# Four graph layers on one core: GpSimd's gathers of layer 2 written out in a straight line, with their source numbers read in place

## The chip, the cores and the metric

The kernel runs on one core of a Trainium2 chip. The core has a matrix engine (PE; its weight loads are listed apart as PEld), a vector engine (DVE), a scalar engine (ACT), GpSimd (POOL) and a queue engine (SP) that issues transfers. The engines run by themselves and meet at semaphores. The metric is the device time of one execution in microseconds (us); lower is better. A comparison of two versions of this kernel can tell a difference of about 0.5% from none.

## What is computed

Four graph layers run one after another on 625 nodes with 512 features and 20000 edges sorted by target node. Each adds to its input and is followed by a layer norm. The change lies in the third, layer 2:

```
msg  = relu(x[src] + edge_attr @ W_e + b_e)          # 20000 x 512
aggr = segment_sum(msg, dst, num_segments=625)
h    = (1.0 + eps) * x + aggr
h    = silu(bn(h @ W1 + b1, g1, beta1))
h    = silu(bn(h @ W2 + b2, g2, beta2))
x    = layernorm(x + h)
```

Everything is float32. Layers 0, 1 and 3 are not touched.

## The kernel before

Layer 2 works on the edges in `CH = 160` chunks of `T = 125` edges; an edge is a partition. Four engines run over the chunks together, most of them in pairs (c, c+1), with the index `j = c % STEP`, `STEP = 8`, naming the buffer.

- **GpSimd** (`pool_l2`) fetches the source nodes' rows of `x + b_e` from device memory (`xb_rows`) into `x_src[:, j, :]`, one indirect DMA (a gather of 125 rows of 2 KB) for each chunk, L1189. There are eight such buffers. The gather of chunk c may start when DVE has used up chunk c-8, which it learns from the semaphore `msg_sum`. The function `done(c)` gives the count that stands for this: chunk number plus 1 plus a credit of 8. The loop body holds two steps of eight chunks. At the head of each step a copy, L1183, takes the eight columns of source numbers of that step out of `src_i` into the small tensor `src_now`, since the address of the numbers must be fixed in the loop body; GpSimd then waits for its own copy. Four gathers more (`AHEAD`) follow the loop; their rows are not used in the result.
- **DVE** (`dve_l2`) adds the gathered rows to the edge product in PSUM for two chunks at a time, 1024 columns (`message`, L1454), four chunks ahead of the sums. Before it does so it waits for the landing of both gathers (`src_in[j]`, 16 counts each). In every group of four chunks it also forms the low part of the rounded messages (`rest_of_message`, L1460, 1024 columns, both inputs in SBUF), the rest of the edge attributes (L1443) and the one-hot matrix of the targets (L1471). When one of the six target ranges (`NR = 6`) is complete, it adds the range from PSUM (`keep_range`, L1479).
- **ACT** (`act_l2`) applies the relu (L1391), rounds attributes (L1380) and copies the turned attributes out of PSUM (L1385).
- **PE** (`pe_l2`) multiplies the attributes with the split `W_e` (L1234, L1235), turns the next attributes (L1227), and sums the messages into the target range by one-hot matmuls (L1248, L1250, L1252). In five of the six ranges two small matmuls, L1280, carry over what the range before left.
- **SP** (`sync_l2`) loads the attributes two chunks at a time (L1148), after it has stored `x + b_e` (L1156) and copied x into the rows `x_rows` (L1160).

On each engine the order is that of the code. The numbers `src_i`, shape 128 x 160, were put in place at the very start of the kernel and nothing writes them afterwards. Nothing else reads `src_now`, `pool_tick` or `src_taken`.

Of the kernel before, what the change touches and what calls it, by code (L numbers as in the profile page):

```python
# [9 lines left out]
I32 = mybir.dt.int32  # L10
# [4 lines left out]
ds = bass.ds  # L15

P = 128
# [8 lines left out]
CH = E // T  # L26
TC = CH // NT
HC = CH // 2
STEP = 8
# [13 lines left out]
AHEAD = 4  # L43
# [18 lines left out]
def done(c):  # L62

    return c + 1 + CREDIT
# [65 lines left out]
def program(nc, x, src, dst, edge_attr, edge_type, edge_weight, p0, p1, p2, p3, out):  # L130

    with ExitStack() as ctx:
        def sem(name):
            return ctx.enter_context(nc.semaphore(name))
# [8 lines left out]
        def up(n):  # L143

            return n + (-n) % 8

        def place(name, shape, dt=F32, at=None, words=None):

            size = 1
            for n in shape[1:]:  # L150
                size *= n
            if at is None:
                at = last[0]
                last[0] += up(size if words is None else words)
            return nc.alloc_sbuf_tensor_at(name, shape, dt, offset=base_bytes + 4 * at)
# [21 lines left out]
        has_in = place("has_in", [P, NT])  # L177
        dst_c = place("dst_c", [P, CH])
        src_i = place("src_i", [P, CH], I32)
        src_now = place("src_now", [P, 2, STEP], I32)  # L180
        ones_row = place("ones_row", [1, P])
        outside = place("outside", [P, 4])
        PS = ctx.enter_context(nc.psum_tensor("PS", [P, 8, 512], F32))
# [206 lines left out]
        xb_stored = sem("xb_stored")  # L390
        rows_in = [sem(f"rows_in{n}") for n in range(STEP // 2)]
        src_in = [sem(f"src_in{n}") for n in range(STEP)]
        pool_tick = sem("pool_tick")
        w_e_in = sem("w_e_in")
        w_e_ready = sem("w_e_ready")
        attr_hi = sem("attr_hi")
# [5 lines left out]
        msg_sum = sem("msg_sum")  # L402
# [54 lines left out]
        any_hot = sem("any_hot")  # L457
        any_added = sem("any_added")
        any_psum = sem("any_psum")
        src_taken = sem("src_taken")  # L460
        w_part = sem("w_part")

        block = ctx.enter_context(nc.Block())
# [710 lines left out]
        def pool_l2(pool):  # L1174
            g = nc.gpsimd
            pool.wait_ge(x_ready, 1)
            g.memset(x_rows[96:P, :, :], 0.0).then_inc(x_rows_clear, 1)
            pool.wait_ge(x_rows_clear, 1)
            pool.wait_ge(xb_stored, 16 * NT)

            def take(step, half):
                pool.wait_ge(msg_sum, done(step * STEP - STEP - 1))
                g.tensor_copy(src_now[:, half, :], src_i[:, ds(step * STEP, STEP)]).then_inc(src_taken, 1)  # L1183
                pool.wait_ge(src_taken, step + 1)

            def gather(c, j, half):
                pool.wait_ge(msg_sum, done(c - STEP))
                pool.sem_inc(pool_tick, 1)
                g.indirect_dma_start(out=x_src[:, j, :], out_offset=None, in_=xb_rows,  # L1189
                                     in_offset=bass.IndirectOffsetOnAxis(  # L1190
                                         ap=src_now[:, half, j:j + 1], axis=0)
                                     ).then_inc(src_in[j], 16)

            with pool.Fori(0, CH // STEP // 2) as two:
                for half in range(2):
                    take(two * 2 + half, half)
                    for j in range(STEP):
                        gather(two * 2 * STEP + half * STEP + j, j, half)
            for j in range(AHEAD):
                gather(CH + j, j, 1)  # L1200

        def pool_l3(pool):

# [728 lines left out]
        @block.gpsimd  # L1932
        def _(pool):
            pool_front(pool)
            pool_count(pool)
            pool_l0(pool)
            pool_l2(pool)
            pool_l3(pool)
# [91 lines left out]
```

## Time and profile before

| | us |
|---|---|
| median of 3 runs | 1524.4 |
| lowest and highest of them | 1520.75, 1528.13 |
| the profiled execution, its own time | 1522.36 |
| span of the profiled execution | 1520.5 |
| PE busy | 1332.2 (88%) |
| DVE busy | 801.4 (53%) |
| ACT busy | 523.2 (34%) |
| GpSimd busy | 219.7 (14%) |

All views below are of that one profiled execution, and their times count from the start of its span. The chunk loop of layer 2 runs in it from about 686 to 952 us. A row of a timeline gives the start, the duration, the engine, the line of the kernel, the operation, and in brackets the idle time of the engine before it with what ended that idle time. "issue" stands there when the profile shows nothing that was waited for.

### The profile page before, as it was taken

How to read it: one execution, taken by the hardware profiler on the slowest of the kernel's cores; microseconds unless marked ns; L12 is line 12 of the kernel's file. 1: busy time of each engine (PE TensorE's matmuls, PEld its weight loads, DVE VectorE, ACT ScalarE, POOL GpSimd, SP SyncE). 2: the span in 40 equal slices, each digit the busy share in tenths (PEclk: the TensorE clock that was granted, in tenths of full speed). 3: DMA queues.
4: the chain of work that ended last, by engine and by line, in shares of the span. 5: the costliest groups of instructions: out<-in, count | busy, mean ns of one | idle time of the engine just before them, and what ended most of it. 6: DMA issues, size and time to landing. Idle time of an engine off the chain costs nothing. (4 is left out here: it accounts for less than half of the span.)

```text
span 1520.5 us, 19259 instructions
## 1 busy us (share of the span) xinstructions
PE 1332.2 (88%) x6454; PEld 977.8 (64%) x6454; DVE 801.4 (53%) x1309; ACT 523.2 (34%) x1014; POOL 219.7 (14%) x240
## 2 busy tenths in 40 slices
PE   4799999999999999742999989985989999899692
PEld 3588778788788878621555555764648875588551
DVE  4899243533444345451877777214447634576414
ACT  1233322322222222101554545334327623375200
POOL 0212100000000000003777777000000000000000
PEclk9899989999999999765999999997999979999797
DMA  3000012010110100414677767012410106001000
GB/s 111 30 2 1 1 35 70 34 68 35 67 36 34 69 34 20 154 44 122 190 199 196 197 190 203 6 56 89 105 66 1 56 1 157 0 1 56 0 1 34
DMA packets 49445, 105.45 MB, mean 69 GB/s; under 512 B 27824, under 2 KB 27952, under 8 KB 44891
## 3 DMA queue, kind: packets, MB, share of 16 engines
q1 hardware_dynamic: 36251, 61.44, 13.0%
q0 software_dynamic: 13120, 43.00, 9.7%
q8 instruction: 49, 0.80, 0.2%
q14 instruction: 25, 0.20, 0.0%
HBM read 92.90 MB, written 2.56 MB: 63 GB/s over the span
## 5 line engine op out<-in xcount | busy, mean ns | idle before, releaser
L1189 POOL DMA_INDIRECT arena<-x_plus_b_e,src_now x164 | 176.0, 1073 | 81.8 <-issue 40.1
L889 DVE TENSOR_TENSOR h_tmp<-PS,b_row 125x512 f32<-125x512 f32 x80 | 55.2, 692 | 172.8 <-PE PS L574 172.7
L574 PE MATMUL PS<-mat_hi,x_hi 128*125 128x512 f32 x340 | 137.4, 404 | 7.6 <-DVE mat_lo L868 4.2
L574 PE MATMUL PS<-mat_lo,x_hi 128*125 128x512 f32 x340 | 136.2, 400 | 0.0
L574 PE MATMUL PS<-mat_hi,x_lo 128*125 128x512 f32 x340 | 135.9, 400 | 0.0
L1234 PE MATMUL PS<-w_e_hi,attr_t 128*125 128x512 f32 x160 | 84.3, 527 | 37.6 <-ACT attr_t L1385 37.1
L1454 DVE TENSOR_TENSOR arena<-PS,arena 125x1024 f32<-125x1024 f32 x80 | 97.6, 1221 | 29.4 <-DMA arena<-x_plus_b_e,src_now 24.6
L627 PE MATMUL PS<-keyed,hot_src 125*128 125x286 bf16 (+21 forms) x1215 | 112.8, 245 | 0.0
L627 PEld LDWEIGHTS PS<-keyed,hot_src 125*128 125x128 bf16 x1215 | 95.0, 98 | 19.9 <-issue 1.1
L1781 ACT ACTIVATE xT<-xT,arena 125x625 f32<-125x625 f32 x80 | 65.5, 818 | 75.3 <-DVE arena L1877 75.3
L1877 DVE CUSTOM_DVE_ANT_0 xT<-PS,pairs 125x625 f32<-125x625 f32 x80 | 64.7, 809 | 41.3 <-PE PS L1680 34.0
L1248 PE MATMUL PS<-arena,hot_dst 125*128 125x512 f32 (+1 forms) x160 | 80.0, 622 | 1.8 <-DVE hot_dst L1471 1.0
L574 PEld LDWEIGHTS PS<-mat_hi,x_hi 128*125 128x125 f32 x340 | 64.5, 190 | 24.2 <-DVE x_lo L919 4.2
L728 PE MATMUL PS<-h_lo_in,here 125*125 125x512 f32 x200 | 79.2, 396 | 0.0
L728 PE MATMUL PS<-h_lo_out,turned 125*125 125x512 f32 x200 | 79.1, 396 | 0.0
L728 PE MATMUL PS<-h_hi_in,here 125*125 125x512 f32 x200 | 79.0, 395 | 0.0
L728 PE MATMUL PS<-h_hi_out,turned 125*125 125x512 f32 x200 | 78.9, 395 | 0.0
L574 PEld LDWEIGHTS PS<-mat_hi,x_lo 128*125 128x125 f32 x340 | 64.4, 189 | 16.8
L574 PEld LDWEIGHTS PS<-mat_lo,x_hi 128*125 128x125 f32 x340 | 64.4, 189 | 15.9
L1391 ACT ACTIVATE arena<-arena 125x1024 f32<-125x1024 f32 x41 | 43.5, 1061 | 88.9 <-DVE arena L1454 85.5
L1234 PEld LDWEIGHTS PS<-w_e_hi,attr_t 128*125 128x125 f32 x160 | 30.6, 191 | 66.6 <-ACT attr_t L1385 55.4
L1460 DVE SCALAR_TENSOR_TENSOR msg_lo<-arena,msg_hi 125x1024 fp32r<-125x1024 f32 x40 | 49.1, 1228 | 42.9 <-issue 37.1
(231 smaller groups left out, 2600.2 us busy)
## 6 DMA issues: line engine op xcount, KB each, us to landing
xT<-in_L_W_rel SPq DMA_DIRECT2D x16, 1024.0 KB, 5.0
annex<-in_L_W SPq DMA_DIRECT2D x3, 2048.0 KB, 12.0
xT<-in_edge_attr SPq DMA_DIRECT2D x85, 62.5 KB
b_row<-in_L_b_rel SPq DMA_DIRECT2D x16, 250.0 KB
arena<-x_plus_b_e,src_now POOLq DMA_INDIRECT x164, 4.0
xN<-in_x SPq DMA_DIRECT2D x2, 1250.0 KB
annex<-in_L_Wq SPq DMA_DIRECT2D x2, 1024.0 KB, 8.6
annex<-in_L_Wk SPq DMA_DIRECT2D x2, 1024.0 KB, 10.0
```

The lines of the kernel that those rows point to most:

```text
L574: mm = nc.tensor.matmul(PS[0:T, bank, :], a[:, at:at + T], b[:, k, :], start=(k == 0 and n == 0), stop=(k == KD - 1 and n == 2))
L627: mm = nc.tensor.matmul(PS[:, use % BANKS, (a - lo) * COEF:(z - lo) * COEF], hot_src[:, c % RING, st, :], keyed[:, c % RING, a - base:z - ...
L728: mm = t_.matmul(PS[0:T, t, :], edges, part[:, k, :], start=False, stop=(k == NT - 1 and part is h_lo[side]), skip_group_check=True)
L889: v.tensor_tensor(h_tmp[:, t % 3, :], PS[0:T, bank_of(side, t), :], b_rows[1 - side][:, :], ALU.add).then_inc(biased, 1)
L1189: g.indirect_dma_start(out=x_src[:, j, :], out_offset=None, in_=xb_rows, in_offset=bass.IndirectOffsetOnAxis(ap=src_now[:, half, j:j + 1], ...
L1234: t_.matmul(PS[0:T, edge_bank(j), :], attr_t[:, j, 0:T], w_e_hi[:, :], start=True, stop=False)
L1248: return t_.matmul(PS[0:n, bank, :], hot_dst2[0:T, slot, 0:n].bitcast(F32), msg[0:T, half, :], start=first, stop=final, skip_group_check=True)
L1391: nc.scalar.activation((msg_hi[0:T, :, :] if j % 4 else msg[0:T, :, :]), msg_in[0:T, j % 4:j % 4 + 2, :], ACT.Relu).then_inc(msg_ready, 2)
L1454: v.tensor_tensor(msg_in[0:T, j % 4:j % 4 + 2, :], PS[0:T, bank:bank + 2, :], x_src[0:T, j:j + 2, :], ALU.add).then_inc(msg_sum, 2)
L1460: v.scalar_tensor_tensor(out=msg_lo[0:T, :, :], in0=msg_in[0:T, j % 4:j % 4 + 2, :], scalar=0.0, in1=msg_hi[0:T, :, :].bitcast(F32), op0=A ...
L1781: nc.scalar.activation(probs[:, n % 2, :], scores[:, n % 2, :], ACT.Exp, bias=top[:, n % 4:n % 4 + 1], scale=-1.0, accum_out=denom[:, n % ...
L1877: v.tensor_tensor_reduce(out=scores[:, n % 2, :], in0=two_banks(0, T), in1=pairs_t[:, n % NT, :], scale=-float(HD) ** -0.5, scalar=-3 * FA ...
```

## The change

The loop on GpSimd is written out: 164 gathers stand one behind another. Each waits on `msg_sum` with a constant, where a register held the value before. Each reads its source numbers straight from its column of `src_i`. The 20 copies into `src_now`, their waits, the register arithmetic, the 164 increments of `pool_tick` and the loop's branch are gone. The count, order, size and target buffers of the gathers are the same, and so is the value that each waits for. No other engine's instructions change.

```diff
@@ -177,7 +177,6 @@
         src_i = place("src_i", [P, CH], I32)
-        src_now = place("src_now", [P, 2, STEP], I32)
         ones_row = place("ones_row", [1, P])
@@ -1178,26 +1175,12 @@
             pool.wait_ge(xb_stored, 16 * NT)
 
-            def take(step, half):
-                pool.wait_ge(msg_sum, done(step * STEP - STEP - 1))
-                g.tensor_copy(src_now[:, half, :], src_i[:, ds(step * STEP, STEP)]).then_inc(src_taken, 1)
-                pool.wait_ge(src_taken, step + 1)
-
-            def gather(c, j, half):
+            for c in range(CH + AHEAD):
+                j = c % STEP
                 pool.wait_ge(msg_sum, done(c - STEP))
-                pool.sem_inc(pool_tick, 1)
                 g.indirect_dma_start(out=x_src[:, j, :], out_offset=None, in_=xb_rows,
-                                     in_offset=bass.IndirectOffsetOnAxis(
-                                         ap=src_now[:, half, j:j + 1], axis=0)
+                                     in_offset=bass.IndirectOffsetOnAxis(ap=src_i[:, c % CH:c % CH + 1], axis=0)
                                      ).then_inc(src_in[j], 16)
-
-            with pool.Fori(0, CH // STEP // 2) as two:
-                for half in range(2):
-                    take(two * 2 + half, half)
-                    for j in range(STEP):
-                        gather(two * 2 * STEP + half * STEP + j, j, half)
-            for j in range(AHEAD):
-                gather(CH + j, j, 1)
```

On GpSimd, at the seam between the two steps of the loop body (`arena` is the tensor that holds `x_src`, `x_plus_b_e` is `xb_rows`), this stood before:

```order
L1189 DMA arena<-x_plus_b_e,src_now 128x512 [waits msg_sum]
L1187 REGISTER_ALU
L1189 DMA arena<-x_plus_b_e,src_now 128x512 [waits msg_sum]
L1182 REGISTER_ALU
L1183 ISA [waits msg_sum]
L1183 COPY src_now<-src_i 128x8
L1184 REGISTER_ALU
L1187 REGISTER_ALU [waits src_taken]
L1189 DMA arena<-x_plus_b_e,src_now 128x512 [waits msg_sum]
L1187 REGISTER_ALU
L1189 DMA arena<-x_plus_b_e,src_now 128x512 [waits msg_sum]
```

On GpSimd, from the last work of layer 1 to the first of layer 3, the whole of layer 2 now reads:

```order
L547 MEMSET pairs 125x3125 [waits tallied]
L1174 MEMSET arena 32x3072 [waits x_ready]
L1181 DMA arena<-x_plus_b_e,src_i 128x512 [waits msg_sum,xb_stored,x_rows_clear]
L1181 DMA arena<-x_plus_b_e,src_i 128x512 [waits msg_sum] x163
L1190 MEMSET k_hi_even 128x1 [waits z_psum]
```

The copy, the register work and the wait for the copy are gone from between the gathers, and with them the loop's branch; one gather follows another, each behind its own wait on `msg_sum`.

On DVE, which waits for the gathers and releases them, four chunks of the loop read alike in both kernels but for line numbers; this is before:

```order
L1460 SCALAR_TENSOR_TENSOR msg_lo<-arena,msg_hi 125x1024 [waits agg_psum,msg_ready]
L1454 TENSOR_TENSOR arena<-PS,arena 125x1024 [waits src_in1,src_in0,msg_ready,edge_psum]
L1443 TENSOR_TENSOR attr_105<-xT,attr_105 125x2x64 [waits attr_hi]
L1471 TENSOR_TENSOR hot_dst_102<-node_f,dst_c 125x512 [waits agg_psum]
L1454 TENSOR_TENSOR arena<-PS,arena 125x1024 [waits src_in3,msg_ready,src_in2,msg_split,edge_psum]
L1443 TENSOR_TENSOR attr_105<-xT,attr_105 125x2x64 [waits attr_hi]
```

Nothing moved here: L1454 waits for two gathers (`src_in`) each time, and L1460 stands just ahead of the first of the two.

## Rows read from the trace of the kernel before

**Rows 1.** Busy time by stretch of the chunk loop: us of each engine, clock, DMA

```profile
core 0: us, PE busy (x) PEld busy (x) DVE busy (x) ACT busy (x) POOL busy (x), PEclk, DMA share, GB/s
725.00:753.00 28.00, 27.33 (x103) 15.98 (x101) 22.67 (x32) 15.15 (x30) 21.02 (x21) 1.00 0.69 196
865.00:893.00 28.00, 24.19 (x89) 13.67 (x87) 21.21 (x28) 12.39 (x25) 19.32 (x22) 1.00 0.70 195
```

**Rows 2.** Groups on GpSimd, 721 to 949 us: busy, mean ns, idle before by releaser

```profile
L1189 POOL DMA_INDIRECT arena<-x_plus_b_e,src_now x152 | 164.4, 1082 | 76.6 <-issue 37.1 <-DVE arena L1454 24.7 <-POOL src_now L1183 14.8
L1183 POOL COPY src_now<-src_i 128x8 int32 x18 | 5.4, 302 | 0.1
```

**Rows 3.** DVE's L1454 from 760 to 950 us: what ended the idle time before it

```profile
L1454 DVE TENSOR_TENSOR arena<-PS,arena x63: 1211/1220/1227, 761.1 to 946.3; 125x1024 f32<-125x1024 f32 x63
...
  ACT arena L1391: 3.6, 7
  DMA arena<-x_plus_b_e,src_now: 3.6, 9
```

**Rows 4.** DVE's L1460 over the whole run: ns min/median/max, first and last start

```profile
L1460 DVE SCALAR_TENSOR_TENSOR msg_lo<-arena,msg_hi x40: 1224/1226/1284, 718.2 to 948.8; 125x1024 fp32r<-125x1024 f32 x40
```

**Rows 5.** Timeline of DVE, one group of chunks early and the first change of range

```profile
735.00 1.23 DVE L1460 SCALAR_TENSOR_TENSOR msg_lo<-arena,msg_hi 125x1024 fp32r<-125x1024 f32 x1 [1.12 <-issue]
736.15 1.22 DVE L1454 TENSOR_TENSOR arena<-PS,arena 125x1024 f32<-125x1024 f32 x1
...
757.35 1.23 DVE L1460 SCALAR_TENSOR_TENSOR msg_lo<-arena,msg_hi 125x1024 fp32r<-125x1024 f32 x1 [1.11 <-issue]
...
760.42 0.74 DVE L1479 SCALAR_TENSOR_TENSOR arena<-arena,annex,PS 128x512 f32<-128x512 f32 x1
...
763.53 1.23 DVE L1460 SCALAR_TENSOR_TENSOR msg_lo<-arena,msg_hi 125x1024 fp32r<-125x1024 f32 x1 [1.03 <-issue]
...
769.93 1.23 DVE L1460 SCALAR_TENSOR_TENSOR msg_lo<-arena,msg_hi 125x1024 fp32r<-125x1024 f32 x1 [1.81 <-ACT msg_hi L1391]
...
878.46 1.23 DVE L1454 TENSOR_TENSOR arena<-PS,arena 125x1024 f32<-125x1024 f32 x1 [0.37 <-DMA arena<-x_plus_b_e,src_now]
```

**Rows 6.** Timeline of GpSimd, two stretches around a copy and one pause

```profile
728.38 0.95 POOL L1189 DMA_INDIRECT arena<-x_plus_b_e,src_now  x1 [0.30 <-DVE arena L1454]
...
735.57 1.47 POOL L1189 DMA_INDIRECT arena<-x_plus_b_e,src_now  x1 [0.30 <-issue]
737.35 1.03 POOL L1189 DMA_INDIRECT arena<-x_plus_b_e,src_now  x1 [0.30 <-issue]
738.38 0.20 POOL L1183 COPY src_now<-src_i 128x8 int32 x1
739.45 0.97 POOL L1189 DMA_INDIRECT arena<-x_plus_b_e,src_now  x1 [0.86 <-DVE arena L1454]
...
798.79 1.17 POOL L1183 COPY src_now<-src_i 128x8 int32 x1
...
874.95 0.95 POOL L1189 DMA_INDIRECT arena<-x_plus_b_e,src_now  x1 [2.06 <-issue]
```

**Rows 7.** Gathers from 721 to 950 us: ns min/median/max, then us from issue to landing

```profile
L1189 POOL DMA_INDIRECT arena<-x_plus_b_e,src_now x152: 940/948/1900, 721.3 to 948.2; - x152
...
DMA to landing us min/median/max: 3.3/4.0/5.3
```

**Rows 8.** Timeline of all engines, the start of layer 2's loop

```profile
675.66 22.82 SPq L1160 DMA_DIRECT2D arena<-xN  x10
...
685.49 0.19 POOL L1183 COPY src_now<-src_i 128x8 int32 x1 [50.38 <-DMA x_plus_b_e<-arena]
686.64 1.15 POOL L1189 DMA_INDIRECT arena<-x_plus_b_e,src_now  x1 [0.96 <-POOL src_now L1183]
...
701.75 0.94 POOL L1189 DMA_INDIRECT arena<-x_plus_b_e,src_now  x1 [0.30 <-issue]
712.67 0.30 ACT L1380 CAST attr<-xT 125x128 fp32r<-125x128 f32 x1 [36.85 <-DMA xT<-in_edge_attr]
...
713.29 0.79 PE L1234 MATMUL PS<-w_e_hi,attr_t 128*125 128x512 f32 x1 [33.93 <-ACT attr_t L1385]
```

More of the change, by code:

```diff
@@ L392, in program @@
         src_in = [sem(f"src_in{n}") for n in range(STEP)]
-        pool_tick = sem("pool_tick")
         w_e_in = sem("w_e_in")
@@ L459, in program @@
         any_psum = sem("any_psum")
-        src_taken = sem("src_taken")
         w_part = sem("w_part")
```

## The prediction

> **What bounds the kernel now.** The table of engines puts PE first with 88%, but the change touches only GpSimd in layer 2, so the question is who ends each wait there. I read the busy times by stretch first, then the groups of GpSimd, then what DVE waited for, and last the timelines of the two.
>
> Early in the loop, from 725 to 753 us, PE is busy 27.33 of 28 us: it sets the pace. From 865 to 893 us it is busy only 24.19 [rows 1]. GpSimd looks light in the page, yet inside the loop it holds 164.4 us of gathers and 5.4 us of copies in some 228 us, and most of what lies between is "issue" and the wait behind its own copy, not a wait for DVE [rows 2]: after the start GpSimd never rests. DVE's addition L1454, from 760 us on, is held 9 times until a gather lands [rows 3]. One row shows it closely: the gather that starts at 874.95 lands at the earliest 3.3 us later, 878.25, and L1454 starts at 878.46 [rows 5 to 7]. Early it is otherwise: the gather at 728.38 is that of chunk 17, counted from the first; it lands about 4.0 us on, at 732.4, and the L1454 that adds chunks 16 and 17 begins at 736.15, so 3.8 us are to spare [rows 5 to 7].
>
> So the loop has two phases. L1460 comes once in every four chunks and serves as a clock. From 718.2 to 757.35 it beats seven times, 39.15 / 7 = 5.59 us each [rows 4, 5]: the pace of PE, DVE and ACT with the gathers ahead. From 757.35 to 948.8 there are 32 beats in 191.5 us, 5.98 us each [rows 4, 5]: GpSimd's pace, with the changes of range among them.
>
> **What the change removes, and its price.** Between two gathers lie 0.30 us. Around a copy there are 0.20 us of copy and 0.86 of waiting [rows 6], so the copy costs 0.20 + 0.86 - 0.30 = 0.76 us in every eight gathers. By the groups it is a little more, since some copies are long (one 1.17 us [rows 6]): 5.4 + 14.8 - 17 x 0.30 = 15.1 us from 721 to 949 us [rows 2]. Register work, `pool_tick` and the branch run on GpSimd's sequencer beside a gather that is under way: the gap is 0.30 us with them. They cost nothing now, and I count nothing for them; the constants' bound is the gap itself, between 0 and 0.30 us a gather, which I take at 0 because the gap looks the same whatever stands in it.
>
> The 15.1 us are no gain in time, for the other engines can use them only until their own pace binds again. Could GpSimd keep that pace? Four gathers take 4 x (0.95 + 0.30) = 5.0 us. On top comes a stall: a gather that starts while L1460 runs ends late. The one at 735.57, inside the L1460 of 735.00 to 736.15 (where L1454 follows), takes 1.47 us, and the next takes 1.03 [rows 5, 6]; the longest takes 1.90 [rows 7]. The end is always near L1460's end plus 0.9 us. That makes a lock between the two: after the stalled gather three more start 1.78, 3.1 and 4.35 us later, and the fifth at 5.6 us, which is where the next L1460 runs, and it again stalls until that one ends. GpSimd thus makes four gathers per beat as long as a beat is between 5.1 and 6.2 us, and loses no ground. The copy is what broke this: every eighth gather came 0.76 us late.
>
> The Trainium skill, "SBUF — State Buffer", section "Who interferes with whom", says that a DVE instruction with two SBUF inputs and a GpSimd instruction that reads SBUF exclude each other, and that the one issued first keeps the ports to its end. The trace agrees for L1460, by the 1.47 us above. By the same rule L1471 (0.69 us, two SBUF inputs) would hold gathers too; that is weighed as a rival below, since no gather of the copied rows starts inside it.
>
> So in the new kernel the whole loop should go at the early pace. From 757.35 on: 32 x 5.59 = 178.9 us. A change of range adds real work: L1479 on DVE (0.74 us) and the carry on PE. The first one took two beats of 6.18 and 6.40 us, so (6.18 + 6.40) - 2 x 5.59 = 1.40 us [rows 5]; there are five within these beats, 7.0 us. Sum 185.9 against 191.5: **5.6 us gained**.
>
> The bounds. Upper: if GpSimd's own lag had already been part of that first change of range, its true price is nearer 0.74 us for L1479 alone, and 5 x 0.66 = 3.3 us more are gained, 8.9 in all. Lower: if the early pace of seven beats has no such reserve later, only the waits that name the gathers go, 3.6 us [rows 3], and of the lag another bit is hidden; I take 3. A pause of 2.06 us with nothing to explain it [rows 6] can recur in a straight stream too, but with 2 to 3.8 us to spare it stays hidden; if the reserve is gone it costs its 1.8 us once.
>
> **The start.** The first copy stood between the store of `x + b_e` and the first gather: 685.49 to 686.64, 1.15 us [rows 8], of which some 0.4 us of dispatch stay. Twelve gathers start by 701.75 and then wait for credit, while ACT waits 36.85 us for attributes which SP could issue only after its ten copies into `x_rows`, and PE starts at 713.29 behind that [rows 8]. The gathers share the DMA engines with those transfers. Coming 0.7 us sooner, they leave 0.7 us sooner; the total of bytes is the same. I take 0.4 us of gain, between a gain of 1.5 and a loss of 1.5, since the order in which the transfers interleave isn't to be read off.
>
> Behind the loop nothing changes: the work that follows hangs on PE's last sums.
>
> **Sum.** 5.6 + 0.4 = 6.0 us. The profiled execution took 1522.36 us, 2.0 below the median of 1524.4; from its own time that gives 1516.4, from the median 1518.4. I forecast 1518.4 us.
>
> **The rivals.**
>
> - *GpSimd stays the bound.* If every DVE instruction with two SBUF inputs held a gather, L1471's 0.69 us would be added to L1460's stall: 5.0 + 0.57 + 0.69 = 6.26 us a beat, above the 5.98 of now. The gain is then 0 to 2 us, 1522 to 1524. For it: the lock can settle at another phase than the early one. Against: the early beats, with gathers running without rest from 721 us, show 5.59 us with eight gathers in each two of them. By the skill's rule on L1471 this is the outcome; the gathers of the rows step around it.
> - *A larger gain.* PE's waits go altogether: in the weak stretch it lacks 27.33 - 24.19 = 3.1 us in 28 [rows 1]. The 191.5 us hold between six and seven such stretches, and were half of them that weak, 3.3 x 3.1 = 10.3 us would come back, and with 1.5 at the start 11.8: 1512.6. Against it: 865 to 893 holds the long pause and is the worst stretch.
> - *Slower, by dearer gathers.* The numbers are read from a column of a 128 x 160 tensor in place of a 128 x 16 one. If that or the constant wait made a gather dearer by d, eight would take 2 x 5.6 + 8d, unhidden. The gain is gone at d = 0.1 us, and at d = 0.15 us the loop's 19 steps lose 19 x 8 x 0.05 = 7.6 us more: 1532. For it speaks nothing; each of the 128 partitions gives one number in both kernels.
> - *Not what it says.* That the stream is straight is seen in the order of instructions, so the copies are gone for certain; that they matter is the open part, and is the first rival.
>
> **How the numbers follow.** Forecast, gain 3 to 9 us: 0.62. GpSimd still the bound, 0 to 3 us: 0.17. Larger gain, over 9 us: 0.15. Slower through gathers or a crowded start: 0.06. What a measurement of this kernel can tell from no change is about 0.5%, 7.6 us, above my forecast of 6.0. Faster than that bound: all of the larger case and 0.10 of the forecast's upper end, 0.25. Slower than it: 0.05. Same: 0.70. The range takes the forecast's own (1515.4 to 1521.4), the case without gain at 1524.4 and most of the larger one at 1512.6: 1512 to 1524.5.
>
> **What would show it.** In the new profile L1454 should be held by no gather after the start; L1460 should beat at 5.6 us from end to end, but for ten beats of about 6.2 and 6.4 at the changes of range; every fourth gather should take about 1.47 us and the rest 0.95 to 1.03; GpSimd should now wait for DVE or stand locked to L1460. The loop's last L1460, at 948.8 now, should start near 942.8. I am wrong if gathers still end DVE's waits (the lock fails), if a beat is longer than 5.6 us without them (the early pace was no true pace), or if a gather of its own takes more than 1.03 us outside L1460.

## The result, and the profile after

| | before | after |
|---|---|---|
| median of 17 runs each, taken in turn | 1520.75 | 1511.47 |
| lowest and highest | 1511.20, 1530.80 | 1504.17, 1517.71 |
| profiled execution, its own time | 1522.36 | 1517.71 |
| its span | 1520.5 | 1515.9 |
| first to last start of the low-part addition | 230.63 | 222.42 |

The changed kernel takes 0.9939 of the time before, interval 0.9917 to 0.9961: 9.3 us less by the medians. The forecast was 1518.4 with a range down to 1512.0; the time fell 0.5 us under the range.

The line numbers moved. What was L1189 (gather) is L1181 now, L1454 is L1437, L1460 is L1443, L1471 is L1454, L1479 is L1462. Below, "the beat" is the distance from one low-part addition to the next (L1460 before, L1443 after; 40 of them, one per four chunks), and "the loop" is the distance from the first to the last.

By stretch, against [rows 1]; the columns are the same:

```profile
core 0: us, PE busy (x) PEld busy (x) DVE busy (x) ACT busy (x) POOL busy (x), PEclk, DMA share, GB/s
725.00:753.00 28.00, 27.36 (x102) 15.82 (x100) 22.67 (x33) 15.14 (x30) 21.87 (x20) 1.00 0.74 206
865.00:893.00 28.00, 26.32 (x97) 15.13 (x96) 22.95 (x31) 14.15 (x29) 21.95 (x20) 1.00 0.72 203
```

The early stretch is as it was. The late one, where PE was busy for 24.19 us, now has 26.32: 2.1 of the missing 3.1 us are back.

The groups on GpSimd from 719 to 950 us, against [rows 2]: busy, mean ns of one, idle before by releaser.

```profile
L1181 POOL DMA_INDIRECT arena<-x_plus_b_e,src_i x152 | 169.8, 1117 | 67.3 <-issue 41.4 <-DVE arena L1437 25.9
```

The copies are gone, but the gathers did not get shorter: 1117 ns in the mean where they took 1082. GpSimd is not faster at its gathers. It only stops falling behind. Of the 25.9 us that it waits for DVE, 19.5 lie before the gather at 719.61, at the start; of the 24.7 in [rows 2] it was 18.7. Beyond the ordinary gaps of 0.30 us only 1.9 us of waiting for DVE are left in the loop.

DVE's additions, first L1437 from 760 to 950 us with what ended the idle time before it, against [rows 3], and then L1443 over the run, against [rows 4]:

```profile
L1437 DVE TENSOR_TENSOR arena<-PS,arena x63: 1211/1219/1225, 759.9 to 936.9; 125x1024 f32<-125x1024 f32 x63
...
  issue: 2.0, 3
```

```profile
L1443 DVE SCALAR_TENSOR_TENSOR msg_lo<-arena,msg_hi x40: 1224/1226/1262, 717.0 to 939.4; 125x1024 fp32r<-125x1024 f32 x40
```

The line "DMA arena" with its 3.6 us in 9 waits has gone, and so has ACT's with 3.6 in 7. The loop runs from 716.98 to 939.40. Before, it ran from 718.20 to 948.83. Its beats, on DVE, at the stretch of [rows 5]:

```profile
756.19 1.23 DVE L1443 SCALAR_TENSOR_TENSOR msg_lo<-arena,msg_hi 125x1024 fp32r<-125x1024 f32 x1 [1.12 <-issue]
...
759.27 0.74 DVE L1462 SCALAR_TENSOR_TENSOR arena<-arena,annex,PS 128x512 f32<-128x512 f32 x1
...
762.37 1.23 DVE L1443 SCALAR_TENSOR_TENSOR msg_lo<-arena,msg_hi 125x1024 fp32r<-125x1024 f32 x1 [1.03 <-issue]
...
768.77 1.23 DVE L1443 SCALAR_TENSOR_TENSOR msg_lo<-arena,msg_hi 125x1024 fp32r<-125x1024 f32 x1 [1.90 <-ACT msg_hi L1374]
...
796.64 1.23 DVE L1443 SCALAR_TENSOR_TENSOR msg_lo<-arena,msg_hi 125x1024 fp32r<-125x1024 f32 x1 [0.38 <-issue]
...
802.25 1.23 DVE L1443 SCALAR_TENSOR_TENSOR msg_lo<-arena,msg_hi 125x1024 fp32r<-125x1024 f32 x1 [1.12 <-issue]
```

The first change of range still takes 6.18 and 6.40 us. After it the beats are 5.52 and 5.61 in turn, 5.57 in the mean, and only five more are long: 6.33, 6.28, 6.18 with 6.32, and 6.27. So the last 32 beats hold 183.2 us where they held 191.5: **8.3 us gained**. The first seven are the same in both kernels, 39.2.

GpSimd beside it; the brackets hold the idle time before a gather, as in [rows 6]:

```profile
762.46 1.96 POOL L1181 DMA_INDIRECT arena<-x_plus_b_e,src_i  x1 [0.30 <-issue]
764.72 1.03 POOL L1181 DMA_INDIRECT arena<-x_plus_b_e,src_i  x1 [0.30 <-issue]
766.06 0.95 POOL L1181 DMA_INDIRECT arena<-x_plus_b_e,src_i  x1 [0.30 <-issue]
767.31 0.95 POOL L1181 DMA_INDIRECT arena<-x_plus_b_e,src_i  x1 [0.30 <-issue]
...
771.40 1.35 POOL L1181 DMA_INDIRECT arena<-x_plus_b_e,src_i  x1 [0.58 <-DVE arena L1437]
```

The gather at 762.46 starts inside the L1443 of 762.37 and takes 1.96 us; three more follow at once. The one at 771.40 had to wait for DVE: GpSimd is ahead.

The start of the loop, all engines, against [rows 8]:

```profile
674.97 23.81 SPq L1157 DMA_DIRECT2D arena<-xN  x10
...
685.27 1.12 POOL L1181 DMA_INDIRECT arena<-x_plus_b_e,src_i  x1 [50.66 <-DMA x_plus_b_e<-arena]
...
711.50 0.30 ACT L1363 CAST attr<-xT 125x128 fp32r<-125x128 f32 x1 [36.37 <-DMA xT<-in_edge_attr]
712.12 0.79 PE L1217 MATMUL PS<-w_e_hi,attr_t 128*125 128x512 f32 x1 [33.53 <-ACT attr_t L1368]
```

SP's ten copies begin 0.69 us sooner than before, which is not the change's doing. PE begins 1.17 sooner. So the start looks about 0.5 us shorter: from the first of SP's copies to PE's start it is 37.63 us before and 37.15 after. Kernels with the same start differ by nearly as much: run 3 below starts as before does and shows 37.53, run 9 starts as the changed kernel does and shows 37.49. So these profiles do not show how much of the 0.5 us is the change's.

With the first beat the loop gained 8.2 us, so the profile shows 8.2 + 0.5 = 8.7, near the 9.3 of the medians, yet its span is only 4.6 shorter. The rest went after the loop. Both kernels do the same work there. By the windows of before, then of after:

```profile
949.00:1520.00 571.00, 493.06 (x2191) 357.03 (x2189) 267.00 (x508) 221.48 (x420) 0.76 (x10) 0.92 0.14 42
```

```profile
940.00:1515.00 575.00, 494.71 (x2190) 359.40 (x2188) 266.41 (x508) 221.22 (x419) 0.61 (x9) 0.91 0.14 41
```

TensorE's granted clock is 0.92 in the one and 0.91 in the other. From the last low-part addition to the end, before took 571.7 us with 94 of them at the 1.2 GHz level, after 576.5 with 104 (added up from windows of 4 us). In the experiments below the same unchanged tail took 567.0 to 578.2 us, and by and large the longer it took, the more of it lay at that level: 77 and 79 us of it in the two shortest, 104 and 111 in the two longest. It varies from execution to execution. A profile's span can't judge a gain of some 9 us here.

The loop can judge it, if its first beat is left out. The clock is still below its full level in that beat, and differently so from profile to profile, while in the 200 us behind it the profiles that were read so show 1.00. The first beat and what follows in the changed kernel, by window:

```profile
717.00:722.70 5.70, 5.52 (x20) 3.32 (x19) 4.56 (x6) 2.66 (x5) 2.48 (x3) 0.82 0.21 54
722.70:922.70 200.00, 193.21 (x711) 111.67 (x711) 161.12 (x219) 106.24 (x211) 155.88 (x141) 1.00 0.73 206
```

and the first beat of run 1 below, 6.50 us long with the clock at 0.71:

```profile
710.50:717.00 6.50, 6.50 (x21) 4.08 (x20) 4.58 (x7) 2.78 (x6) 3.23 (x3) 0.71 0.28 66
```

So for each run "38 beats" is given beside the loop: its length without the first beat. It is 225.0 us before (230.63 - 5.61) and 216.7 after (222.42 - 5.73), again 8.3 apart.

### The profile page after: what moved, and what is told of

It reads as the page before. It is cut to its first block, busy times and chain, and to the rows that moved or that the text cites. A ratio compares the mean times of both kernels' runs of the same rounds, so it can differ in the third digit from the quotient of the medians.

```text
span 1515.9 us, 18834 instructions
## 1 busy us (share of the span) xinstructions
PE 1331.9 (88%) x6454; PEld 981.3 (65%) x6454; DVE 799.3 (53%) x1309; ACT 522.9 (34%) x1014; POOL 219.5 (14%) x220
## 4 chain that ended last, share of the span: by engine, by line
PE 83%; DVE 7%; issue 3%; ACT 2%; DMA 2%; SPq 2%; DVEq 0%; ACTq 0%; PEldq 0%
PE PS L571 15%; PE PS L725 12%; PE PS L624 7%; PE PS L1637 5%; PE PS L1649 5%; PE PS L1231 4%; PE PS L1663 4%; PE PS L1687 4%; PE PS L1673 3%; PE PS L1217 3%; PE PS L1344 2%; PE PS L1720 2%; PE PS L1727 2%; PE PS L1334 2%; PE PS L1218 2%
## 5 line engine op out<-in xcount | busy, mean ns | idle before, releaser
L1181 POOL DMA_INDIRECT arena<-x_plus_b_e,src_i x164 | 181.3, 1105 | 121.3 <-DMA x_plus_b_e<-arena 50.7
L1437 DVE TENSOR_TENSOR arena<-PS,arena 125x1024 f32<-125x1024 f32 x80 | 97.5, 1219 | 21.7 <-DMA arena<-x_plus_b_e,src_i 19.6
L1443 DVE SCALAR_TENSOR_TENSOR msg_lo<-arena,msg_hi 125x1024 fp32r<-125x1024 f32 x40 | 49.1, 1227 | 43.1 <-issue 38.4
```

What stands on the lines that cost most here:

```text
L1437: v.tensor_tensor(msg_in[0:T, j % 4:j % 4 + 2, :], PS[0:T, bank:bank + 2, :], x_src[0:T, j:j + 2, :], ALU.add).then_inc(msg_sum, 2)
```

## The experiments

The theory that the prediction left: the copy costs GpSimd 0.76 us in every eight gathers, this breaks the lock between gathers and L1460, and without it PE, DVE and ACT set the pace. Open were what in the 0.76 us costs, whether the lock is needed, and whether loop and constants matter by themselves.

**1. The straight stream, with the copies put back** (without `pool_tick`).

```diff
             for c in range(CH + AHEAD):
                 j = c % STEP
+                half = c // STEP % 2 if c < CH else 1
+                if j == 0 and c < CH:
+                    step = c // STEP
+                    pool.wait_ge(msg_sum, done(step * STEP - STEP - 1))
+                    g.tensor_copy(src_now[:, half, :], src_i[:, step * STEP:step * STEP + STEP]).then_inc(src_taken, 1)
+                    pool.wait_ge(src_taken, step + 1)
                 pool.wait_ge(msg_sum, done(c - STEP))
```

> The straight line of 164 gathers with constant waits, but with the 20 copies of source numbers and the waits behind them as before. My theory: the copy with its wait (0.76 us in eight gathers) is all that made GpSimd slow, so this runs as the kernel before: from the first to the last L1460 about 230 us (230.6 before, 222.4 in the changed kernel), waits of DVE for gathers, ratio 0.998 to 1.002. Rival: the loop, its register waits and its branch cost as much as the copies: then some 226 us and ratio near 0.997, and if they cost it all, 222 us and 0.994.

Measured: 0.9932 of before, interval 0.9905 to 0.9960; the loop takes 223.10 us, its 38 beats 216.6. With all 20 copies back, nothing of the gain is lost. The theory that the copy is the cost fell here. GpSimd's timeline in this kernel, around one copy:

```profile
730.47 1.03 POOL L1189 DMA_INDIRECT arena<-x_plus_b_e,src_now  x1 [0.30 <-issue]
731.51 0.19 POOL L1186 COPY src_now<-src_i 128x8 int32<-128x8 int32 x1
731.98 0.97 POOL L1189 DMA_INDIRECT arena<-x_plus_b_e,src_now  x1 [0.27 <-POOL src_now L1186]
```

The copy is as long as before, but 0.27 us follow it, not 0.86. From one gather's end to the next one's start it is usually 0.47 us, where before it was 1.07: 0.17 more than an ordinary gap. At four of the 19 copies behind the first it is 0.6 to 1.07.

**2. The old loop, with the copy half a step early.** The registers, `pool_tick` and the branch stay.

```diff
+            g.tensor_copy(src_now[:, 0, :], src_i[:, 0:STEP]).then_inc(src_taken, 1)
+            with pool.Fori(0, CH // STEP // SLOTS) as four:
+                for slot in range(SLOTS):
+                    pool.wait_ge(src_taken, four * SLOTS + slot + 1)
                     for j in range(STEP):
-                        gather(two * 2 * STEP + half * STEP + j, j, half)
+                        gather(four * SLOTS * STEP + slot * STEP + j, j, slot)
+                        if j == 3:
+                            g.tensor_copy(src_now[:, (slot + 1) % SLOTS, :],
+                                          src_i[:, ds(four * SLOTS * STEP + (slot + 1) * STEP, STEP)]
+                                          ).then_inc(src_taken, 1)
```

> The loop with register waits stays; each copy is made half a step ahead into one of four small buffers, so that no gather waits for the copy just before it. My theory: what costs is the dispatch behind the copy (0.86 us), not the 0.20 us of the copy; this is then as fast as the changed kernel, 222 to 223.5 us from the first to the last L1460, ratio 0.992 to 0.996. Rival (loop and registers count): 226 us or more, no gain over 0.997.

Measured: 0.9928, interval 0.9904 to 0.9952; loop 222.80 us, 38 beats 216.6. A loop with registers, 164 increments and copies is as fast as the straight stream. Around a copy the distance is 0.37 us, 0.07 more than ordinary:

```profile
736.40 1.03 POOL L1184 DMA_INDIRECT arena<-x_plus_b_e,src_now  x1 [0.30 <-issue]
737.43 0.20 POOL L1197 COPY src_now<-src_i 128x8 int32 x1
737.79 0.97 POOL L1184 DMA_INDIRECT arena<-x_plus_b_e,src_now  x1 [0.16 <-issue]
```

What costs is thus not the loop, but what happens when a gather stands right behind a wait for the copy. Run 1 has that order too and loses nothing, so something else must come to it; run 8 looks for it.

**3. Before, with L1460 reading one input from SBUF.** The low part of the messages then gets other values; the instructions and their sizes are the same.

```diff
-                v.scalar_tensor_tensor(out=msg_lo[0:T, :, :], in0=msg_in[0:T, j % 4:j % 4 + 2, :], scalar=0.0,
+                v.scalar_tensor_tensor(out=msg_lo[0:T, :, :], in0=PS[0:T, 0:1, 256:257].broadcast_to([T, 2, D]), scalar=0.0,
```

> The kernel before with one edit on DVE: L1460 reads its first input, a single repeated number, from PSUM in place of the sum in SBUF, so it has one input in SBUF and not two; msg_lo then holds other values. My theory: the copies alone would fit (8 x 1.25 + 0.76 = 10.8 us in two beats of 5.57), and only together with the stall of gathers that start inside L1460 do they exceed the beat. Then no gather takes over 1.1 us, DVE waits for none after the start, and the loop takes 222 to 223 us with the copies in it. Rival, that the copy alone makes GpSimd the bound: 230 us as before.

Measured: 0.9922, interval 0.9888 to 0.9955; loop 222.32 us, 38 beats 216.7, with GpSimd's code as it was.

```profile
L1189 POOL DMA_INDIRECT arena<-x_plus_b_e,src_now x152: 941/947/1015, 720.6 to 935.6; - x152
...
  POOL src_now L1183: 13.0, 15
```

```profile
L1460 DVE SCALAR_TENSOR_TENSOR msg_lo<-PS,msg_hi x40: 1223/1224/1226, 717.5 to 939.8; 125x1024 fp32r<-125x1024 f32 x40
```

From 720 to 950 us no gather takes over 1.015 us now, where 1.90 was the longest [rows 7], while GpSimd still waits 13.0 us behind its copies. L1460 itself is as long as ever. The hold of L1460 on the gathers is real, and a distance of this size around the copy harms only together with it.

**4 and 5. A filler on GpSimd in place of the copy**, in the changed kernel: 128 x 384, then 128 x 900 numbers set to zero ahead of each eighth gather.

```diff
+                if j == 0 and c < CH:
+                    if c:
+                        pool.wait_ge(filled, c // STEP)
+                    g.memset(filler[:, 0:384], 0.0).then_inc(filled, 1)
                 pool.wait_ge(msg_sum, done(c - STEP))
```

> The changed kernel with one memset of 128 x 384 on GpSimd ahead of every eighth gather: some 0.45 us more in eight gathers. Reckoned as a rule of the two engines by the rows (a gather every 1.25 us; one that starts in the first 1.1 us of L1460 ends 0.91 us after L1460; a beat of 5.57 us), eight gathers take two beats, 11.1 us, for any extra up to 0.6 us, and then jump to 11.8 to 12.1. So here no loss: 222.3 to 223.5 us from the first to the last L1460, ratio 0.992 to 0.996, no wait of DVE for a gather in the loop. Rival, that each delay costs in proportion (what a memory of the prices 0.76 and 0.37 would give): 226 us or more.

> As the run with 384 columns, but 128 x 900: some 0.85 us more in eight gathers, above the jump at 0.6 to 0.65 us. My theory: eight gathers take 12.0 to 12.15 us, DVE waits for gathers again from about 40 us into the loop, and the first to the last L1460 take 229 to 233 us though the stream is straight, waits are constants and nothing is copied; ratio 0.998 to 1.003. Rival, that the loop's register waits are what made the kernel before slow: 223 us, since they are not here.

Measured, 384: 0.9942, interval 0.9919 to 0.9966; loop 222.81, 38 beats 216.6; the distance around the filler is 0.60 us, 0.30 more than ordinary, and it costs nothing. Measured, 900: 0.9975, interval 0.9944 to 1.0007; loop 232.53 in the profiled execution, 38 beats 226.1. GpSimd and then DVE's L1443 (L1449 there) with a wait of its L1437 (L1443 there):

```profile
730.73 1.03 POOL L1187 DMA_INDIRECT arena<-x_plus_b_e,src_i  x1 [0.30 <-issue]
731.76 0.86 POOL L1185 MEMSET filler<- 128x900 f32 x1
732.78 0.95 POOL L1187 DMA_INDIRECT arena<-x_plus_b_e,src_i  x1 [0.16 <-DVE arena L1443]
734.04 1.91 POOL L1187 DMA_INDIRECT arena<-x_plus_b_e,src_i  x1 [0.30 <-issue]
```

```profile
L1449 DVE SCALAR_TENSOR_TENSOR msg_lo<-arena,msg_hi x40: 1224/1226/1266, 710.8 to 943.3; 125x1024 fp32r<-125x1024 f32 x40
...
  DMA arena<-x_plus_b_e,src_i: 25.4, 9
```

Here the distance is 1.03 us, 0.73 more than ordinary, about the copy's old one. The next gathers meet the addition badly, one takes 1.91, and DVE waits for rows again: of the 25.4 us in 9 waits, 19.7 in two lie at the start, where the kernel before has two such waits as well, and 5.7 us in seven in the loop. A delay of this size is enough, whatever makes it. By the medians, though, this kernel loses 5.0 us against the small filler (1515.55 against 1510.53), not the 9.5 that its profile shows in the 38 beats. Its profiled execution took 1523.28, 7.7 above its own median, so the loss may differ between executions near the edge; one profile can't show that.

**6. A filler of 128 x 700**, for the shape of the curve between them.

> The changed kernel with a memset of 128 x 700 ahead of every eighth gather: the gap there is 0.86 us by the two widths run (0.60 with 384, 1.03 with 900 columns), 0.56 us more than 0.30. The lock reckoned puts the jump at 0.62. So no loss: 222.3 to 223.8 us. If the cost rose in proportion between 0.30 (222.8) and 0.73 (232.5), it would be 228.5.

Measured: 0.9953, interval 0.9931 to 0.9975; loop 224.80, 38 beats 218.3: 1.7 us are lost. The extra is 0.56 us. The beats are those of the changed kernel but for two, 6.41 and 6.20 us, where it has 5.52 and 5.53; they hold 1.6 of the 1.7. The loss begins a little sooner and less sharply than was reckoned, and the loop is 1 us above the range expected.

**7. The large filler with one SBUF input in L1443**, both edits from above together.

> The run with the memset of 128 x 900 (232.5 us), with L1460 reading its first input from PSUM, a repeated single number, so that msg_lo holds other values. If the lock between gather and L1460 is what turns 0.73 us into a loss of 10, it goes: 222 to 223 us and no gather over 1.2 us. If 0.73 us by itself is too much for GpSimd, it stays at 230 or more.

Measured: 0.9904, interval 0.9872 to 0.9936; loop 222.08, 38 beats 216.5. The fillers stand there and their distance is 1.02 to 1.03 us as before, but nothing is lost:

```profile
736.70 0.87 POOL L1185 MEMSET filler<- 128x900 f32 x1
```

```profile
L1449 DVE SCALAR_TENSOR_TENSOR msg_lo<-PS,msg_hi x40: 1223/1225/1226, 717.8 to 939.8; 125x1024 fp32r<-125x1024 f32 x40
```

With run 3 this settles it from the other side: the delay needs the hold of L1443 (L1449 here) to do harm. One expectation missed. Gathers over 1.2 us are left, up to 1.41: 26 of them begin inside the comparison of the targets (L1460 here, `hot_dst`), which still has two inputs in SBUF, and they take 8.8 us more than 0.95 each in all.

```profile
772.02 1.36 POOL L1187 DMA_INDIRECT arena<-x_plus_b_e,src_i  x1 [0.34 <-DVE arena L1443]
```

The loop absorbs this hold together with the fillers; it did not absorb that of L1443 together with them.

**8. Run 1, and the increment of `pool_tick` back.** One line more than in a kernel that had the whole gain:

```diff
                 pool.wait_ge(msg_sum, done(c - STEP))
+                pool.sem_inc(pool_tick, 1)
                 g.indirect_dma_start(out=x_src[:, j, :], out_offset=None, in_=xb_rows,
```

> The straight line with constant waits and the 20 copies, and now also with the increment of pool_tick between the wait and each gather, as before. Without the increment the gap between two gathers around a copy was 0.47 us, in the kernel before 1.07. My theory now: the increment is an instruction of its own, it takes the waits, and GpSimd's sequencer begins with the gather behind it only when the copy is over; so the gap is 1.0 to 1.1 us, over the jump at 0.92, and the loop takes 229 to 232 us from the first to the last L1460. Rival, that the register arithmetic of the waits is what stands in the way: the gap stays at 0.5 and the loop at 223.

Measured: 1.0000, interval 0.9973 to 1.0027; loop 231.81, 38 beats 225.2. The gain is gone. In its trace GpSimd around one copy reads:

```profile
738.33 1.03 POOL L1191 DMA_INDIRECT arena<-x_plus_b_e,src_now  x1 [0.30 <-issue]
739.35 0.21 POOL L1187 COPY src_now<-src_i 128x8 int32<-128x8 int32 x1
740.37 0.97 POOL L1191 DMA_INDIRECT arena<-x_plus_b_e,src_now  x1 [0.81 <-DVE arena L1447]
741.64 1.91 POOL L1191 DMA_INDIRECT arena<-x_plus_b_e,src_now  x1 [0.30 <-issue]
```

and the groups, the gather with who ended its waits, then the low-part addition:

```profile
L1191 POOL DMA_INDIRECT arena<-x_plus_b_e,src_now x164: 942/950/1957, 686.0 to 949.3; - x164
...
  POOL src_now L1187: 13.1, 16
...
L1453 DVE SCALAR_TENSOR_TENSOR msg_lo<-arena,msg_hi x40: 1224/1226/1227, 718.3 to 950.1; 125x1024 fp32r<-125x1024 f32 x40
```

The gather at 740.37 starts 0.81 us behind the copy, where it was 0.27 in run 1; typical distances from gather to gather are 1.01 and 0.47. So the increment makes 0.54 us of a delay that appears only behind the copy; between ordinary gathers the gap stays 0.30. What differs in the code is that the wait for the copy and the wait for `msg_sum` now come ahead of an instruction of their own, and the gather's instruction comes behind that. That the gather then needs 0.54 us from its own dispatch to its start, which otherwise passes while a gather is under way, is my reading; no row shows the dispatch. Taking `pool_tick` alone out of the old loop was not tried, so that 0.54 us is its price in the straight stream.

**9. The changed kernel without the carry** (L1280 before), to price a change of range. Nodes at the five borders between ranges lack what the carry brings.

```diff
-                if nth == CARRY_AFTER and r > 0:
-                    carry(r)
```

> The changed kernel without the ten small matmuls L1280 that carry a range's overhang into the next; the sums of edges near a range's border are then missing. Prices the changes of range, which I had put at 1.40 us each, 7.0 in all, where the changed kernel shows 4.8. My theory: the carry is the beat of about 6.3 us in five of seven long beats (0.7 us each), and the two beats of 6.18 are L1479's; without it 222.4 falls by 3.0 to 3.6 us to about 219. Rival, that L1479 on DVE is the price and the carry hides: under 1 us gained.

Measured: 0.9904, interval 0.9870 to 0.9938; loop 219.30; the 38 beats are 212.8, 3.9 us less than with it. Only two long beats are left besides the first of the loop, both of 6.19 us, both at an L1462 (`keep_range`). At the other three changes of range among the 38 beats `keep_range` costs nothing; the beats in which it falls are 5.53, 5.61 and 5.48. By the ratios this kernel is 5.3 us below the changed one, with intervals of about 5 us on each, so the times don't speak against 3.9.

**10. Attributes first.** The start still waits 33.5 us on PE for attributes behind SP's ten copies. The loads of the first step go ahead of the copies here, and DVE waits for the copies only where it first needs them.

```diff
+            for pair in range(STEP // 2):
+                sp.wait_ge(attr_lo, done(2 * pair + 1))
+                load_pair(pair, STEP * T + 2 * pair * T)
             sp.wait_ge(x_rows_clear, 1)
...
-            with sp.Fori(0, CH // STEP - 1) as before:
-                step = before + 1
+            with sp.Fori(0, CH // STEP - 2) as before:
+                step = before + 2
...
+                if r == 0:
+                    dve.wait_ge(x_rows_in, 16 * len(PIECES))
...
-            dve.wait_ge(x_rows_in, 16 * len(PIECES))
```

> The changed kernel, with the attribute loads of the second step issued by SP ahead of the ten copies into x_rows, and DVE's wait for x_rows moved to the first range that it closes. Tests what the start of the loop hangs on. My theory: PE starts the loop at 712 because these loads are queued behind x_rows; it now starts at 697 to 701, when the first gathers have landed, and the kernel is 10 to 13 us faster than the changed one, ratio to before 0.985 to 0.988. Rival: the gathers' crowd on the DMA engines is what delays the start, so that whichever goes first the loop starts after 708, and it gains under 4 us.

Measured: 0.9833, interval 0.9791 to 0.9875, median 1498.41 of four executions between 1492.31 and 1511.22; loop 227.75. The first low-part addition now starts 704.24 - 684.90 = 19.3 us after the first gather, where it was 716.98 - 685.27 = 31.7. A part is given back: the third beat is 11.02 us, since ACT then waits for the next step's attributes, which now stand behind the copies:

```profile
720.09 0.30 ACT L1366 CAST attr<-xT 125x128 fp32r<-125x128 f32 x1 [4.77 <-DMA xT<-in_edge_attr]
```

**11 and 12. The ten copies in three parts**, three, four and three, each behind the loads of one more step; the second run is the same kernel again.

```diff
+            load_step(1)
             sp.wait_ge(x_rows_clear, 1)
-            for r, a, z in PIECES:
+            for n, (r, a, z) in enumerate(PIECES):
+                if n in (3, 7):
+                    load_step(2 + n // 5)
```

> The run with the attributes first, with the ten copies into x_rows spread: three behind the loads of step 1, four behind those of step 2, three behind those of step 3. In the run before, the third beat took 11.0 us, because the loads of step 2 again stood behind the copies. My theory: that beat is 5.6 us now, the first L1460 starts at 702 to 705 and the last at 925 to 928, 4 to 6 us sooner than with the attributes first only; ratio to before 0.978 to 0.982. Rival: the copies only move, and another beat takes the loss: 930 or later.

> The same kernel as the one with the copies into x_rows spread, timed in more rounds, since that one had four executions only (0.9859, interval 0.9807 to 0.991) and its interval overlaps with that of the changed kernel (0.9917 to 0.9961) nearly. From the traces, 11.3 us less than the changed kernel from the first gather to the last L1460, and the changed kernel is 0.9939: I expect 0.984 to 0.989, with an interval that ends below 0.9917.

Measured: 0.9859, interval 0.9807 to 0.9910, then 0.9838, interval 0.9804 to 0.9872; medians 1497.80 and 1498.38. From the first gather to the last low-part addition it takes 242.8 and 245.9 us, against 247.1 in run 10, 254.1 in the changed kernel and 262.2 before. The long beat of 11.02 is spread (7.01 and 6.76 us in the one, 6.77 and 9.06 in the other), but the medians don't tell this version from run 10. What was expected of run 11, a ratio of 0.978 to 0.982 and no long beat left, did not come; its rival, that the loss moves to other beats, did in part. All three beat before by 22 to 24 us by the medians of their rounds. Against the changed kernel the medians show about 13 us, the stretch from the first gather to the last low-part addition 7.0, 11.3 and 8.2: the sign is sure, the size is not.

What the loop shows, in one table; each row is one profiled execution. "Extra" is the usual distance around the copy or filler, less the ordinary gap of 0.30 us.

| kernel | L1460's SBUF inputs | extra, us | loop, us | its 38 beats |
|---|---|---|---|---|
| changed kernel | 2 | 0 | 222.4 | 216.7 |
| 2, copy half a step early | 2 | 0.07 | 222.8 | 216.6 |
| 1, copies, no tick | 2 | 0.17 | 223.1 | 216.6 |
| 4, filler 384 | 2 | 0.30 | 222.8 | 216.6 |
| 6, filler 700 | 2 | 0.56 | 224.8 | 218.3 |
| 8, copies and tick | 2 | 0.71 | 231.8 | 225.2 |
| 5, filler 900 | 2 | 0.73 | 232.5 | 226.1 |
| before | 2 | 0.76 | 230.6 | 225.0 |
| 3, before | 1 | 0.76 | 222.3 | 216.7 |
| 7, filler 900 | 1 | 0.73 | 222.1 | 216.5 |

## Why the prediction was right or wrong

**Where the gain comes from: right.** The loop was in two phases, and the second, GpSimd's, is gone. L1437 is held by no gather after the start, and the beats run at the early pace to the end. The early pace was a true pace: 5.57 us from 762 to 939 us where no range changes.

**The lock: right, and shown.** In the new profile 30 gathers that start inside L1443 take 1.29 to 1.96 us, and each ends 0.81 to 0.84 us behind the end of L1443. I had expected 1.47 us for every fourth; eight take 1.95 or 1.96. Runs 3 and 7 take L1443's second SBUF input away and the hold with it. The holds also give way: the mean gather takes 1105 ns in the changed kernel and 1088 with the filler of 384, so a gather that comes later into L1443 is held for less. As I read it, this is how GpSimd, with only 1.9 us of true waiting for DVE, can carry a delay of 0.30 us in every eight gathers. The rule of the Trainium skill, "SBUF — State Buffer", section "Who interferes with whom", that I weighed there agrees as to the two inputs. It says too that the one issued first keeps the ports, and no L1443 took over 1.26 us, also where a gather had begun ahead of it; the cost of that side shows in no duration.

**The rival on L1471: its mechanism holds, its outcome doesn't.** I had doubted that L1471 (L1454 now) holds gathers, since none of the copied rows began inside it. In the new profile ten gathers do. Nine take 1.29 to 1.35 us where 0.95 is usual, as at 771.40, and one 1.04; this was among my signs of being wrong, a gather over 1.03 us outside L1460. But the rival added L1471's whole 0.69 us to every beat. Only ten of 152 gathers meet it, they add 3.6 us in all, and nine of them had just waited for DVE, so that GpSimd was ahead when it was held. DVE waits for no gather in this loop: GpSimd did not stay the bound. A gather is held only if it starts inside the operation, and by what is left of it.

**The price of the copy: right in size, wrong in kind.** "The copy costs 0.76 us in every eight gathers" and "register work, `pool_tick` and the branch ... cost nothing now" was one step, and it failed. The 0.76 us are there, but run 1 keeps the copies and has an extra of 0.17; adding the increment gives 0.71. By these two runs 0.54 of the 0.76 us hang on `pool_tick`, which I had priced at nothing because the gap between ordinary gathers is 0.30 with it. That something hides it there, the gather under way, and nothing behind the wait for a copy, is the reading of run 8 and not shown. The forecast was not hurt, since the change removes both. A reader who had concluded that the copies must go would have been wrong: removing the increment (in the straight stream, run 1), moving the copy (in the old loop, run 2), or removing the copy each gives the whole gain.

**The size of the gain: too small.** I said 5.6 us in the loop and measured 8.2 (8.3 from the 757-us beat on). This is the step of the sum that failed, and two terms of it were mis-sized:

- *The change of range*, taken at 1.40 us times five, 7.0 in all. It measured 5.0: with beats of 5.57 the first costs 1.44, the fourth 1.36, and the other three 0.76, 0.71 and 0.70. Only at two of the five does L1462 lengthen a beat; there it starts 3.1 and 2.3 us behind the low-part addition, at the others 4.2 to 4.4. I expected ten long beats and seven came. Run 9 gives the carry 3.9 us and leaves 2 x (6.19 - 5.57) = 1.2 for L1462, 5.1 together. Where I took the first change for all, my own upper bound, 0.74 us for most of them, was nearer.
- *The clean beat*, 5.59 us, measured 5.57. Over 32 beats this is 0.7 us. With the 2.0 of the first term that is the 2.7 us by which 8.3 exceeds 5.6. The 5.59 came from seven beats, among them the first, which the clock touches, and one of 5.68 at their end.

**The start: not shown.** 0.4 us were forecast and the two profiles differ by about 0.5, but kernels with the same start differ by up to 0.3 (37.15 and 37.49 us). That the forecast and the profiles agree may be luck.

**The reference.** I subtracted from 1524.4, the median of three runs. Over 17 runs the median of before is 1520.75, 3.65 lower; a gain of exactly 6.0 would have read 1514.75. So of the 6.9 us between forecast and result, 3.65 are the level and 3.3 the gain (9.3 against 6.0). Three runs that span 7.4 us are a weak level, and the range should have taken that in. This is what put the time below the range: from 1524.4 a gain of 9.3 us would have read 1515.1, inside it, and from 1520.75 the range would have begun at 1508.35, below the 1511.47 that came.

**The chances.** 0.6% less, with an interval of 0.39% to 0.83%, lies across the bound of 0.5%, a little on the faster side, for which I had 0.25. My bounds of 3 to 9 us for the gain were right for the loop and the start, 8.8 us together, and too low at the upper end for the medians' 9.3.

## What to carry to other kernels

A delay on an engine that serves others isn't priced by its length but against the reserve of that engine, its holds by other engines included: here up to 0.30 us per eight gathers cost nothing, 0.56 cost 1.7 us in the loop and 0.71 cost 8.6, each in one profile. An instruction that costs nothing in a full stream may cost half a microsecond behind a wait (0.54 here); look for what stands between a wait and the transfer that it releases. Where the clock makes spans vary by as much as the gain, compare the stretch that the change touches, from one named instruction to another, and only where the granted clock is the same.

## What the hardware showed that was not expected

- A separate semaphore increment between wait and gather adds 0.54 us behind a copy (run 8 against run 1) and nothing between ordinary gathers.
- The threshold: from an extra of 0.30 to 0.71 us the 38 beats go from 216.6 to 225.2 us, 6.9 of the 8.6 above 0.56. Up to 0.30 they agree within 0.1 us over four kernels.
- Register waits, a loop branch and copies on GpSimd cost nothing when no gather waits behind the copy (run 2: 38 beats of 216.6 against 216.7 us).
- A comparison of 125 x 512 with two SBUF inputs (L1454 after) holds gathers too: ten that start inside it take 1.04 to 1.35 us where 0.95 is usual. With one SBUF input in L1443 and the filler of 900 it is 26, up to 1.41 us (run 7).
- A gather that is held ends 0.81 to 0.84 us behind the end of L1443, whenever it started inside it; L1443 itself stays at 1.22 to 1.26 us.
- The unchanged 570 us behind the loop take 567.0 to 578.2 us from profile to profile, with 77 to 111 us at the 1.2 GHz level of the granted clock.
